# Row numbers of a gather pass held in SBUF with the gathers written out, and the first list's ranks taken sixteen digits at a time

### What does this kernel compute?

```python
# layer 0 (SAGE): message of an edge = relu([h[src], w_edge] @ W1.T + b1), summed per dst
#                 h_lin = relu([h, sums] @ W2.T); h_lin / max(norm, 1e-12)
# layer 1 (RGCN): sum over edges of (h @ weight[edge_type])[col], per row; relu(. + bias)
# layer 2 (GAT):  8 heads, leaky relu scores, softmax per dst (with self loops), batch norm, + h
# layer 3 (GCN):  h = segment_sum(dinv[row] * dinv[col] * h[col], row) @ W + b; leaky relu
edge_index = jnp.stack([src, dst])
h = jnp.maximum(_layernorm(x, axis=-1), 0.0)
x = x + _L0_gnn_ref(h, edge_attr_3, src, dst, W1, b1, W2)
h = jnp.maximum(_layernorm(x, axis=-1), 0.0)
x = x + _L1_gnn_ref(h, edge_index, edge_type_8, weight, bias)
h = jnp.maximum(_layernorm(x, axis=-1), 0.0)
x = x + _L2_gnn_ref(h, edge_index, W, att_src, att_dst, bias, gamma, beta)
h = jnp.maximum(_layernorm(x, axis=-1), 0.0)
x = x + _L3_gnn_ref(h, edge_index, W, b)
```

### What does the change do?

Four things are changed. (1) In `pair_pass` the word of each record that holds the table row is loaded for the whole list into a resident tile of 128 x 784 words, by three DMAs of one word per packet (16, 128 and 640 tiles); the 784 gathers are written out without a loop, take their row numbers from it, and wait for a count `free` that SyncE raises when a slot is used. (2) For the fourth pass this tile is loaded at the head of the attention update, ahead of the stores of the table. (3) The places of the first 64 columns are made by sixteen digits to a PSUM tile and one reduction for each tile. (4) The statistics of x are taken in that same stage, whose share of scatters takes in that of the former `stats_stage`, and the list's records are cleared by GpSimd instead of VectorE. The store of the old x now waits for the store before it.

```diff
-CUTS = 0.061, 0.102, 0.184, 0.327, 0.367, 0.388, 0.592
+CUTS = 0.102, 0.184, 0.327, 0.367, 0.388, 0.592
...
             nc.gpsimd.memset(begins[:, :], 0.0).then_inc(begun, 1)
+            if not by_dst:
+                nc.gpsimd.memset(rec[:, :, :], 0.0).then_inc(wiped, 1)
...
-            link(nc.vector.memset(rec[:, :, :], 0.0))
+            if by_dst:
+                link(nc.vector.memset(rec[:, :, :], 0.0))
...
-    blocks = ((0, HEAD), (HEAD, COLS)) if kept else ((0, COLS),)
-    steps = [(k, d) for k in range(len(blocks)) for d in range(NB)]
+    at = HEAD if kept else 0
+    many = 1024 // HEAD
+    lots = [(d, min(many, NB - d)) for d in range(0, NB, many)] if kept else []
...
+        head_end = min(end, max(first, at // U)) if kept else end
+        head, scatter = Scatter(nc, c, edges, first, head_end), Scatter(nc, c, edges, head_end, end)
...
+            for k, (d, n) in enumerate(lots):
+                dve.wait_ge(lotted, k + 1)
+                nc.vector.tensor_reduce(best[:, k, :], psG[k][:, 0:n * HEAD].rearrange("p (d n) -> p n d", n=HEAD),
+                                        AX.X, ALU.max).then_inc(best_of, 1)
+            if kept:
+                dve.wait_ge(best_of, len(lots))
+                nc.vector.tensor_reduce(most[:, :], best[:, :, :].rearrange("p k n -> p n k"), AX.X, ALU.max).then_inc(best_of, 1)
+                dve.wait_ge(best_of, len(lots) + 1)
+                dve.wait_ge(padded, 2)
+                nc.vector.tensor_tensor(pos[:, 0:HEAD], pos[:, 0:HEAD], most[:, :], ALU.max).then_inc(best_of, 1)
+                dve.wait_ge(best_of, len(lots) + 2)
+                place(0, HEAD)
...
+            if kept:
+                ring = Ring(NB, 7)
+                gate = Gate(dve, c.passed["dve"])
+
+                def a_round(i):
+                    norm_steps(nc, c, dve, gate, ring, i, (stats, moments), stated)
+                peeled(dve, ring.rounds, a_round)
+                norm_ends(nc, c, dve, roots)
...
+            for k, (d, n) in enumerate(lots):
+                for q in range(n):
+                    to = psG[k][:, q * HEAD:(q + 1) * HEAD]
+                    nc.tensor.matmul(to, c.digit_of[0:64 + NB, d + q:d + q + 1].to_broadcast([64 + NB, P]),
+                                     edges.begins[0:64 + NB, 0:HEAD], start=True, stop=False, skip_group_check=True)
+                    last = nc.tensor.matmul(to, c.rank_of[:, :], same[:, d + q, 0:HEAD], start=False, stop=True, skip_group_check=True)
+                last.then_inc(lotted, 1)
...
     def keep(self, sp, i):
         c, rows = self.c, self.c.sh.LAST if isinstance(i, int) and i == self.NB - 1 else P
+        wait_count(sp, self.kept, 16 * i)
...
+def words_of(rec_d, word):
+
+    return rec_d.rearrange("(t p) w -> p t w", p=P).bitcast(I32)[:, :, word:word + 1]
...
-        tile_rec = sb("tile_rec", [P, U, REC], F32)
+        rows_i = c.rows_3 if ahead_of_pass else sb("rows_i", [P, sh.COLS, 1], I32)
...
+        parts = () if ahead_of_pass else ((0, U), (U, 8 * U), (9 * U, sh.COLS - 9 * U))
...
+            for (first, n), landed_in in zip(parts, rows_in):
+                sp.dma_start(rows_i[:, first:first + n, :], words_of(rec_d, index_word)[:, first:first + n, :],
+                             allow_slow_non_contiguous=True).then_inc(landed_in, 16)
+
             def step(i, u):
                 if after is not None and u == 4 and tiles.at(i, u) is not None:
                     after.keep(sp, i)
-                if (t := tiles.at(i, u)) is not None:
-                    if tiles.at(i, u, U) is not None:
-                        if u == 0:
-                            pairs_of.load(i)
-
-                        sp.wait_ge(used, pairs_of.of(u))
-                        gate.step()
-                    sp.dma_start(tile_rec[:, u, :], rec_d[bass.ds(P * (tiles.count(t) - 1), P), :]).then_inc(tile_in[u], 16)
+                if tiles.at(i, u) is not None and tiles.at(i, u, U) is not None:
+                    if u == 0:
+                        pairs_of.load(i)
+
+                    sp.wait_ge(used, pairs_of.of(u))
+                    gate.step()
+                    sp.sem_inc(free, 1)
                 if (t := tiles.at(i, u, AHEAD)) is not None:
                     sp.wait_ge(row_in[t[1]], 16 * (t[0] + 1))
                     sp.sem_inc(landed, 1)
...
-            gate = Gate(pool, c.passed["pool"])
-
-            def step(i, u):
-                t = tiles.at(i, u)
-                pool.wait_ge(tile_in[u], 16 * (t[0] + 1))
-                gate.step()
-                nc.gpsimd.indirect_dma_start(got[:, u, 0:width], None, table,
-                                             bass.IndirectOffsetOnAxis(tile_rec[:, u, index_word:index_word + 1].bitcast(I32), 0)
-                                             ).then_inc(row_in[u], 16)
-
-            tiles.run(pool, step)
+            for t in range(sh.COLS):
+                for (first, n), landed_in in zip(parts, rows_in):
+                    if t == first:
+                        pool.wait_ge(landed_in, 16)
+                if t >= U:
+                    pool.wait_ge(free, t - U + 1)
+                nc.gpsimd.indirect_dma_start(got[:, t % U, 0:width], None, table,
+                                             bass.IndirectOffsetOnAxis(rows_i[:, t, :], 0)).then_inc(row_in[t % U], 16)
             scatter.run(pool)
...
-def stats_stage(nc, c, edges, first, end):
...
+            sp.dma_start(c.rows_3[:, :, :], words_of(c.rec_src, 2), allow_slow_non_contiguous=True).then_inc(w_in, 16)
             sp.dma_start(c.w3[:, :, :], c.w3_in.rearrange("(k p) n -> p k n", p=P)).then_inc(w_in, 16)
...
-            stage(nc, stats_stage, c, of_src, cut[0], cut[1])
-            stage(nc, table_stage, c, 0, of_src, cut[1], cut[2])
+            stage(nc, table_stage, c, 0, of_src, cut[0], cut[1])
```

More of the change, by code:

```diff
@@ L293, in list_stage @@
         chain, recorded, written, x_in, begun = sem("chain"), sem("recorded"), sem("written"), sem("x_in"), sem("begun")
+        wiped = sem("wiped")
         scatter = Scatter(nc, c, other, first, end)
@@ L369, in _ @@
                 nc.vector.tensor_scalar(same[:, d % ring, :], key[:, :], float(d), None, ALU.is_equal).then_inc(masked, 1)
+            if not by_dst:
+                dve.wait_ge(wiped, 1)
             nc.vector.tensor_copy(rec[:, :, 1], node_i[:, :])
@@ L462, in place_stage @@
     kept = kind == "src"
-    blocks = ((0, HEAD), (HEAD, COLS)) if kept else ((0, COLS),)
-    steps = [(k, d) for k in range(len(blocks)) for d in range(NB)]
+    at = HEAD if kept else 0
+    many = 1024 // HEAD
+    lots = [(d, min(many, NB - d)) for d in range(0, NB, many)] if kept else []
+    halves = [(p, min(p + 512, COLS)) for p in range(at, COLS, 512)]
     with ExitStack() as st:
@@ L471, in place_stage @@
         masked, ranked, raised, padded = sem("masked_here"), sem("ranked_here"), sem("raised"), sem("padded_here")
-        placed = sem("placed_here")
-        scatter = Scatter(nc, c, edges, first, end)
+        placed, lotted, best_of = sem("placed_here"), sem("lotted"), sem("best_of")
+        head_end = min(end, max(first, at // U)) if kept else end
+        head, scatter = Scatter(nc, c, edges, first, head_end), Scatter(nc, c, edges, head_end, end)
+        if kept:
+            best, most = sb("best", [P, len(lots), HEAD]), sb("most", [P, HEAD])
+            stats, moments = sb("stats", [P, 7, 6]), sb("moments", [P, 7, 2])
+            stated = sem("stated")
+            roots = [sem(x) for x in ("begun_norm", "rooted_norm", "ended_norm")]
         block = st.enter_context(nc.Block())
[L475 to L480, removed]
+        assert len(lots) <= 4
         @block.gpsimd
@@ L488, in _, with place @@
                                     base=-sh.E, pattern=[[1, COLS]], channel_multiplier=COLS).then_inc(padded, 1)
-            if end > first:
+            if head_end > first:
                 pool.wait_ge(placed, 1)
+                head.gate.step()
+                head.run(pool)
+            if end > head_end:
+                pool.wait_ge(placed, 2)
                 scatter.gate.step()
-            scatter.run(pool)
+                scatter.run(pool)
         @block.vector
         def _(dve):
-            for n in range(len(steps) + 2):
-                if n < len(steps) and not kept:
-                    d = steps[n][1]
+            def place(a, z):
+                nc.vector.tensor_scalar(edges.rec[:, a:z, PLACE:PLACE + 1].bitcast(I32).rearrange("p n a -> p (n a)"),
+                                        pos[:, a:z], -AWAY, None, ALU.add).then_inc(placed, 1)
+            for k, (d, n) in enumerate(lots):
[10 more added lines that the diff above has]
+                place(0, HEAD)
+            for n in range(NB + 2):
+                if n < NB and not kept:
                     wait_count(dve, ranked, n - 3)
-                    nc.vector.tensor_scalar(same[:, d % 4, :], edges.key[:, :], float(d), None, ALU.is_equal).then_inc(masked, 1)
```

(49 more changed lines are left out.)

### What did one profiled run look like?

How to read it: one execution, slowest core, us unless ns; L and a number is a source line. 1 busy time by engine, 2 the same in 40 slices (tenths; PEclk the granted TensorE clock), 3 DMA queues, 4 the chain that set the end, 5 groups by cost and what they waited for, 6 DMA issues and landing times. The chain is left out here.

```text
span 5380.3 us, 119801 instructions
## 1 busy us (share of the span) xinstructions
PE 3664.1 (68%) x13279; PEld 2363.6 (44%) x13284; DVE 3285.4 (61%) x11588; ACT 1449.6 (27%) x4442; POOL 3828.8 (71%) x4006
## 2 busy tenths in 40 slices
PE   5414777777765994666666657777777747666666
PEld 2312444443453442444444436666666634444443
DVE  6334777777743332565665667777777775555555
ACT  0302444444442110000000016666666530000000
POOL 4676777777677776777777757777777537777776
PEclk8755777778777997777777769888888767777777
DMA  2212444544401442555455534444444335555554
GB/s 59 65 33 53 111 112 111 112 111 106 104 9 31 151 151 86 121 123 118 116 118 119 117 86 109 110 109 109 109 109 109 88 98 116 118 118 118 118 119 105
DMA packets 1094517, 549.68 MB, mean 102 GB/s; under 512 B 899805, under 2 KB 991518, under 8 KB 1094169
## 3 DMA queue, kind: packets, MB, share of 16 engines
q0 software_dynamic: 177920, 424.21, 28.7%
q1 hardware_dynamic: 542904, 99.21, 9.5%
q10 hardware_dynamic: 373600, 25.30, 4.4%
HBM read 458.21 MB, written 89.82 MB: 102 GB/s over the span
## 5 line engine op out<-in xcount | busy, mean ns | idle before, releaser
L1718 PE MATMUL psS_plain_src<-got_plain_src,hot_plain_src 128*128 x3328 | 1278.6, 524 | 729.9 <-DVE sums L1592 431.9
L1718 PEld LDWEIGHTS psS_plain_src<-got_plain_src,hot_plain_src 128*128 128x128 f32 x3328 | 754.7, 252 | 1218.9 <-issue 1123.2
L685 POOL DMA_INDIRECT got_attend_dst<-dram_gtab,recs_attend_dst x832 | 814.2, 979 | 288.5 <-issue 176.9
L1592 DVE TENSOR_TENSOR sums<-sums,psS_plain_src 128x257 f32 x1664 | 699.7, 420 | 474.1 <-PE psS_plain_src L1718 268.8
L561 POOL DMA_INDIRECT dram_rec_src<-rec_src x784 | 765.8, 977 | 286.0 <-issue 241.1
L1564 POOL DMA_INDIRECT got_plain_src<-dram_xtab,tile_rec_plain_src x784 | 747.6, 954 | 284.6 <-issue 208.9
L1564 POOL DMA_INDIRECT got_edge_mlp_dst<-dram_ptab,tile_rec_edge_mlp_dst x784 | 743.2, 948 | 258.2 <-issue 219.4
L1564 POOL DMA_INDIRECT got_plain_src<-dram_htab,tile_rec_plain_src x784 | 744.5, 950 | 241.6 <-issue 216.7
L1729 PE MATMUL psS_edge_mlp_dst<-msg_edge_mlp_dst,hot_edge_mlp_dst 128*128 128x256 f32 x1664 | 679.0, 530 | 174.9 <-DVE sage_sums L1592 160.5
L880 PE MATMUL psS_attend_dst<-msg_attend_dst,hot_attend_dst 128*128 128x264 f32 x1664 | 613.1, 455 | 37.1 <-DVE sums L722 16.2
L1729 PEld LDWEIGHTS psS_edge_mlp_dst<-msg_edge_mlp_dst,hot_edge_mlp_dst 128*128 128x128 f32 x1664 | 361.1, 249 | 314.1 <-DVE sage_sums L1592 148.1
(11 more groups left out here) (366 smaller groups left out, 4091.8 us busy)
## 6 DMA issues: line engine op xcount, KB each, us to landing
dram_xtab<-out_tab SPq DMA_DIRECT2D x48, 1024.0 KB
recs_plain_src<-dram_rec_src ACTq DMA_DIRECT2D x1664, 4.0 KB
tile_rec_plain_src<-dram_rec_src SPq DMA_DIRECT2D x1568, 4.0 KB
recs_edge_mlp_dst<-dram_rec_dst ACTq DMA_DIRECT2D x832, 4.0 KB
recs_attend_dst<-dram_rec_dst SPq DMA_DIRECT2D x832, 4.0 KB
got_attend_dst<-dram_gtab,recs_attend_dst POOLq DMA_INDIRECT x832
dram_rec_src<-rec_src POOLq DMA_INDIRECT x784, 2.1
tile_rec_edge_mlp_dst<-dram_rec_dst SPq DMA_DIRECT2D x784, 4.0 KB
```

The costliest lines, as they stand in the source:

```text
L685: nc.gpsimd.indirect_dma_start(got[:, u, 0:w], None, table, bass.IndirectOffsetOnAxis(rec_i[:, u, index_word:index_word + 1], 0)).then_inc ...
L1592: nc.vector.tensor_tensor(here, here, psS[t[1] % banks][:, 0:cols], ALU.add).then_inc(added, 1)
L1718: nc.tensor.matmul(psS[t[1] % banks][:, 0:cols], hot[:, t[1], :], flat[:, bass.ds(slots.of(u), cols)], start=True, stop=True).then_inc(sum ...
```

### How fast was the old version?

| | us |
|---|---|
| median of 3 runs | 5384.74 (5384.34 to 5388.97) |
| the profiled execution's own time | 5382.15 |
| its span in the profile | 5380.3 |
| mean granted clock of TensorE | 0.781 of full speed |
| GpSimd busy | 3828.8 (71%), 4006 instructions |
| TensorE busy, matmul | 3664.1 (68%) |
| VectorE busy | 3285.4 (61%) |
| ScalarE busy | 1449.6 (27%) |
| bytes moved by DMA | 549.68 MB, 102 GB/s over the span |

### What did the forecast say?

GpSimd, at 1.25 us per indirect transfer, was taken to bound the kernel almost everywhere the change acts. Terms -20 -15 -30 -3 +5 +40 +5 gave -18 us, 5367 us; range 5330 to 5480, chances 0.46 faster, 0.40 slower.

### What happened to the run time?

About level: a run takes 0.29% more time than it did.

The changed kernel is slower: 5403.83 us median (5397.75 to 5408.1) against 5388.15 us (5379.26 to 5396.12) for the kernel before, a ratio of 1.0029 with a 95% interval of 1.002 to 1.0038, so 15.7 us. The profiled execution took 5409.05 us with a span of 5407.3 us, 27 us over the profiled one of before.

A forecast was written before the change was run, and what follows sets the result against it.

The forecast's parts named there:

- GpSimd's pace is the same in a loop and written out: Gather passes: 1.25 us per gather either way, 979 us for 783, so writing them out gains nothing at that pace.
- A list takes at least 63 us: Loading row numbers: 100,352 four-byte packets at 10 ns each on sixteen engines take at least 63 us.
- The second pass stands about 40 us: Second pass: SyncE waits, 22 us in, for the first stored block of x queued behind the list; about 40 us lost.
- The attention update loses 5 us: Attention update: the fourth pass's list precedes the table's stores, costing 5 us.
- The front gives 20 us: Stages ahead of the first pass: first scatter 13 us earlier and one stage boundary gone, together 20 us saved.
- a stage boundary of 5 to 6: Front: one stage boundary, 5 to 6 us without a transfer, goes.
- The three passes get 15, 30 and 3 us of waits back: First, second and fourth pass: of about 19, 50 and 4 us of waits, 15, 30 and 3 us come back.
- where 5 were forecast: First pass: most of the list's load hides, with 5 us lost for its first parts.
- The strongest way to a slower kernel: Four-byte packets at 20 ns or worse beside gathers: list takes 127 us, second pass stands about 100 us, total 5445 us.

The follow-up runs named there:

- the front alone: Changed kernel with the gather passes and attention update of the kernel before: 5371.47 us against 5383.94 us for the kernel before, ratio 0.9975.
- the late stores: Changed kernel with the second pass's first five stores of the old x issued only at tiles 64 to 76: 5371.24 us, 0.9982 of the kernel before.
- the pass undone: Changed kernel whose second pass alone loads records tile by tile and gathers in a loop: 5373.63 us, 0.9968 of the kernel before.

### Why was the prediction wrong?

It said 5367 us, 18 us faster; the change made the kernel 15.7 us slower (ratio 1.0029, 1.002 to 1.0038). The main cause of the outcome is the instruction that stands behind a list of 100,352 four-byte packets on SyncE's queue. In the second pass that is the first store of the old x: SyncE stood 51.85 us at its issue, freed no slots of the gather ring, and GpSimd's 17th gather waited 45.49 us. In the attention update it is the load of the weights: 59.35 us at the issue, and GpSimd stood 9 us longer before the fourth pass. With the stores moved behind the reading of the list and the fourth list issued by ScalarE, the same kernel took 0.9947 of the time before (0.9933 to 0.996) instead of 1.0029. The prediction had this price in its sum, and nearly in full. The step that failed is the savings set against it: the waits that the three passes would get back, and the gain of the front.

Point by point:

- **GpSimd's pace is the same in a loop and written out, so writing out buys nothing.** Right. The kernel before with its gathers written out alone took 0.9996 of its time (0.9986 to 1.0007).
- **A list takes at least 63 us, from 10 ns for a packet of the small-packet queue.** The size was right: 66.5 us from the first load until the store behind it had issued, and 60.1 us in the attention update, a little under the bound. The working was partly lucky. Its 10 ns were the time of one packet on a queue that kept the engines busy for 4.4% of the span; a packet of the list took 15.8 ns, and only because packets overlap did each engine still read one in 10.2 ns. The Trainium skill, "DMA: Bandwidth & Descriptors", section "Rules for kernel authors", says that a strided last dimension becomes one descriptor per element; the trace agrees, with 83,358 packets for 0.33 MB.
- **The second pass stands about 40 us because SyncE waits for a store queued behind the list.** The reason (a store queued behind the list) and the size were right (45.49 us), the place was off: SyncE stood at the issue of the first store, at the fifth tile and 14.7 us after it began to load the list, and not in the new wait for that store's landing ahead of the second one, 22 us into the pass. That the size still came near is partly luck, since SyncE stood 51.85 us and the 16 gathers of the ring covered the start of it.
- **The attention update loses 5 us.** GpSimd's idle time there grew by 9.05 us (111.54 instead of 102.49 us).
- **The front gives 20 us.** This is one of the two steps that failed; its own terms, 13 us and a stage boundary of 5 to 6, make 18 to 19. The first scatter came 10.96 us earlier, not 13: clearing the records elsewhere gained only 0.4 us at the end of that stage, because VectorE then waited 5.35 us for the source indices to be loaded. The stage boundary that went was worth 6.74 us, but the next one grew from 5.41 to 9.40 us and a scatter waited 1.93 us. At the first scatter of the table stage 12.2 us were left, and the front alone, timed, gave 12.5 us.
- **The three passes get 15, 30 and 3 us of waits back.** This failed most. The waits of the kernel before were charged in part to the small record loads, and I took most of them for theirs. In the first pass most are still there with the list resident, now charged to SyncE's count of freed slots, and SyncE in turn waits for VectorE, which reads the gathered rows. GpSimd's waits in the first pass before and after, then SyncE's after (us, times, longest; each GpSimd wait holds the 0.30 us that any gather has before it):

```profile
POOL got_edge_mlp_dst L1564 <- DMA tile_rec_edge_mlp_dst<-dram_rec_dst: 38.8, 73, 3.2
```

```profile
POOL got_edge_mlp_dst L1622 <- SPq L1598: 60.7, 157, 3.6
```

```profile
SPq L166 <- DVE pre_edge_mlp_dst L1677: 210.1, 205, 5.7
```

Beyond the 0.30 us each that is 16.9 us before and 13.6 after. The pass from first to last gather got 2.9 us shorter, less than two traces of the same pass can differ; its first gather came 2.4 us later than with the front alone (471.7 against 469.3 us), where 5 were forecast. In the second pass about 20 us came back (1029.0 less 1054.0 and the 45.49 of the stall). In the fourth nothing did, 1.7 us more.

So the savings were forecast at 68 us and came to some 35 (12, 3, 20, and none in the fourth), while the prices, forecast at 50 us, came to about 57 (45.5, 9 and 2.4). The sign hung on the savings: with 68 us against 57 the kernel would still have been faster. The strongest way to a slower kernel, packets at 20 ns or worse beside the gathers, didn't happen: they came at 14.8 ns on each engine. The range held the time, the direction was wrong.

Two things stay open. One is the exact size of the second pass's loss. With the late stores its trace is 39.8 us shorter where the timed ratios give 25, and with the pass undone 21 us shorter where the ratios give 33; with both waits away the two agree better, 33.1 us in that pass and 9 before the fourth against 44 in all. The other is why an issue stands: for want of room in the queue, or because packets are still being made for the list. No run tells these apart. The list as three DMAs took 14.63 us to issue, 12.80 of them for the third, and the list as one DMA 0.72 us, while what followed stood in either case.

The Trainium skill, "DMA: Bandwidth & Descriptors", section "Issuing engines are not separate DMA queues", says that issuing from several engines saves only the sequencer's time at the issue, usually small beside the transfer. The first half agrees with the trace, since the list's packets ran at the same pace from ScalarE's queue (95,315 in 59 us); but that time was 59.35 us here, all of it SyncE's, and moving the list to the other engine gave 8 us back (1.0029 to 1.0014).

### What carries over to other kernels?

A load of many tiny packets is cheap for the transfers beside it and dear for the instruction that issues next on the same engine, so put it on an engine that has nothing to issue or to signal for as long as it takes to read, or put what follows it later. In this kernel that turned 15.7 us lost into 28 us gained. When an in-order engine hands out buffers and reports arrivals, count every issue in its stream that may stand as a wait of all who depend on it. A wait charged to a load is the load's only if the buffer that it fills was free earlier: removing the load leaves the wait for the buffer. Of the 50 us that the second pass spent above GpSimd's own pace, the resident list gave back about 20, and of the 19 of the first pass about 3.

### What did the runs show of the hardware?

- A transfer of 4-byte elements ran at 0.64 ns an element over 16 engines (83,358 packets in 53 us). With row gathers beside it, 57,465 packets went through in 53 us (0.92 ns each) and the gathers kept their pace of 1.25 us.
- The three DMAs of a list left SyncE after 14.63 us, while 83,358 of its 100,352 packets were still to be read; the next DMA, a store of 128 rows, then stood 51.85 us. In another stage the load of a list as one DMA issued in 0.72 us, and the next DMA stood 59.35 us.
- One VectorE reduction over 1024 PSUM columns to 64 took 1.22 us. Three of them, a fourth over the last digit's 64 columns and their combination replaced 49 dependent maxima of 15.83 us, and the place computed from them began 10.95 us earlier (46.14 instead of 57.09 us).
